# Attention in a language-model kernel: SyncE's fetches and turns in a new order, and ScalarE rounding all below-diagonal steps from the exponential

## The chip, the cores and the metric

The kernel runs as one program on one core of one Trainium2 chip. The metric is the time of one execution on the device in microseconds. A core has a tensor engine (PE), a vector engine (DVE), a scalar engine (ACT), GpSimd (POOL) and SyncE (SP), which here issues the transfers. Each engine goes through its own list of instructions in order; semaphores tie the lists together.

## The reference

The model is a token mixer of four layers, a layer norm, causal attention with 16 heads of size 64 over a latent of rank 128, a second layer norm and a routed feed-forward part with eight experts. The change is in the attention alone, on two sequences of 2048 tokens:

```python
latent_kv = x @ w_kv_down
kv = latent_kv @ w_kv_up
k, v = (kv[..., :HD], kv[..., HD:])
q = (x @ w_q).reshape(Bx, Tx, N_HEAD, HEAD_SIZE)
att = jnp.einsum('bqhd,bkhd->bhqk', q, k) * scale
att = jnp.where(causal, att, -jnp.inf)
att = jax.nn.softmax(att, axis=-1)
y = jnp.einsum('bhqk,bkhd->bqhd', att, v)
```

## The kernel before

The stages follow one another: token mixer, latent, attention, router, experts. In the attention a **job** is one head of one sequence; there are 32, g = 0 to 31, in rounds of four (two heads of two sequences, a pair of heads per round). The first seven rounds are the body of a loop, and the eighth is written out after it. A job -1 ahead of the loop only prepares job 0. A job with hh odd (1 or 3) is called odd here, one with hh even (0 or 2) even. Odd jobs are of the pair's second head (h = 1).

A job has 40 **steps**, one for each block of 128 keys by 512 queries at or below the diagonal: 4, 8, 12 and 16 steps for the four query blocks qb. Sixteen steps touch the diagonal; the other 24 are `BELOW`. Values are kept nearly exact by splitting each number in a rounded part (hi) and the rest (lo), in a format that TensorE multiplies in one pass. In each step TensorE does, for the step four ahead (`LAG`), two products that make scores in one of two PSUM banks (`ps_s`, L1347, L1348); then what the weave gives to this step; then for the step itself three products with the values (L1359, L1360, L1362). The scores already hold minus the row's maximum, which stands as one more row of the head's operands, `q_hm`.

For each step ScalarE takes the exponential to `e` (L1245). The rounded part `e_hi` is made in one of two ways. In two thirds of the below-diagonal steps (`ACT_ROUNDS`, 16 in a job) ScalarE takes the exponential of the same scores again with a rounding output (L1249), and GpSimd subtracts (`e_lo`, L1178). In the other 24 GpSimd rounds `e` (L1195; on the diagonal it masks first, L1191) and VectorE subtracts (L1327). TensorE may write a score bank again when the last reader is through: `scores_free` waits for the second exponential where there is one. The rings have five places for `e`, `e_hi` and `e_lo`.

The **weave** gives each step of job g its share of the preparation of job g + 1: projections of q and k (`proj`, odd jobs), of v (even jobs), the row maxima, 40 products of L1430 with VectorE's reductions (L1308, L1312), and, at the end of each query block of maxima, `max_end`: VectorE writes minus the maxima of four blocks of 128 rows to `minus_max` (L1320). Both ends of an odd job matter here. The operands of head 0 are in `q_both[0]`, `k_both[0]`, those of head 1 in `q_both[1]`, `k_both[1]`. In an odd job SyncE places head 0's from `parts` (place_first, at steps 2, 5, 8, 11, four transfers each, L1093 to L1100) and puts head 1's in memory (`second`, L1102). At step 0 of the even job that follows it fetches head 1's back (place_second, four times four transfers, L1110 to L1114). Maxima are wanted along a row while they are made along partitions, so SyncE **turns** them: out to memory in elements of four bytes (L1122), a wait for the landing, and back as one row (L1126), both at `max_end`. SyncE also stores the outputs at the ends of the query blocks (steps 3, 11, 23, 39; L1083, L1084).

TensorE waits at the first maximum of a query block for `placed` (the operands of job g + 1), and at the first score of a query block for `turned` (its maxima).

## Time and profile before

| | |
|---|---|
| median of 3 runs | 3594.92 us (3587.62 to 3598.60) |
| profiled execution | 3617.44 us, its span 3615.7 us |
| mean granted clock of TensorE | 0.924 |
| busy in the span | PE 3032.0, DVE 2389.7, POOL 1943.9, ACT 1696.7 us |
| L1245 exponentials | 1280, 682.9 us |
| L1249 second exponentials | 512, 305.0 us |
| L1178 splits on POOL | 512, 676.4 us |
| L1195 roundings on POOL | 768, 439.9 us |
| attention_max_row, at_minus_max out | 128 transfers of 2.0 KB |

A line of waits names the engine and line that waited, what released it, the total in us, how often, and the longest. A line of the timeline has the start, the duration, the engine and line, out<-in, the shape and, in brackets, the idle time before it with its releaser. SPq is SyncE issuing a transfer. PE durations overlap: full-size products start some 0.23 us apart at the full clock and last 0.39.

### The profile page before, as it was taken

How to read it: one execution, taken by the hardware profiler on the slowest of the kernel's cores; microseconds unless marked ns; L12 is line 12 of the kernel's file. 1: busy time of each engine (PE TensorE's matmuls, PEld its weight loads, DVE VectorE, ACT ScalarE, POOL GpSimd, SP SyncE). 2: the span in 40 equal slices, each digit the busy share in tenths (PEclk: the TensorE clock that was granted, in tenths of full speed). 3: DMA queues.
4: the chain of work that ended last, by engine and by line, in shares of the span. 5: the costliest groups of instructions: out<-in, count | busy, mean ns of one | idle time of the engine just before them, and what ended most of it. 6: DMA issues, size and time to landing. Idle time of an engine off the chain costs nothing. (4 is left out here: it accounts for less than half of the span.)

```text
span 3615.7 us, 56778 instructions
## 1 busy us (share of the span) xinstructions
PE 3032.0 (84%) x13750; PEld 2206.6 (61%) x13750; DVE 2389.7 (66%) x4706; ACT 1696.7 (47%) x3266; POOL 1943.9 (54%) x2455
## 2 busy tenths in 40 slices
PE   6999999997677987978978978978988978788387
PEld 4766777775355655656656656656656655466276
DVE  5888888886655656756756756756656656556654
ACT  4556555554244544544544544544544544500154
POOL 4556766565155655655655655655655645700054
PEclk8999999999788999999988988989999988889699
DMA  4000000000424324323323333233233223243144
GB/s 129 18 1 1 30 12 12 1 12 8 113 43 104 68 52 97 68 62 87 68 61 87 69 68 82 67 70 79 67 75 75 67 62 83 82 146 106 57 109 100
DMA packets 201111, 234.80 MB, mean 65 GB/s; under 512 B 93152, under 2 KB 125152, under 8 KB 196448
## 3 DMA queue, kind: packets, MB, share of 16 engines
q1 hardware_dynamic: 182624, 209.03, 23.7%
q0 software_dynamic: 7680, 12.72, 1.8%
q10 hardware_dynamic: 10496, 9.51, 0.8%
q14 instruction: 190, 1.56, 0.4%
q8 instruction: 121, 1.98, 0.3%
HBM read 113.09 MB, written 67.76 MB: 50 GB/s over the span
## 5 line engine op out<-in xcount | busy, mean ns | idle before, releaser
L1245 ACT ACTIVATE at_e<-at_ps_s 128x512 f32<-128x512 f32 (+3 forms) x1280 | 682.9, 535 | 790.3 <-PE at_ps_s L1348 717.2
L1178 POOL TENSOR_TENSOR at_e_lo<-at_e,at_e_hi 128x512 fp32r<-128x512 f32 x512 | 676.4, 1331 | 521.1 <-ACT at_e_hi L1249 495.4
L1430 PE MATMUL at_ps_m<-at_k_both,at_q_both 128*128 128x512 f32 (+3 forms) x1280 | 478.6, 400 | 310.9 <-DMA at_k_both<-attention_second 239.8
L1312 DVE TENSOR_REDUCE at_part_max<-at_ps_m 128x1 f32<-128x512 f32 x768 | 523.5, 686 | 177.4 <-PE at_ps_m L1430 172.0
L1327 DVE TENSOR_TENSOR at_e_lo<-at_e,at_e_hi 128x512 fp32r<-128x512 f32 (+3 forms) x768 | 506.0, 659 | 134.0 <-POOL at_e_hi L1195 131.6
L1308 DVE CUSTOM_DVE_ANT_0 at_ps_m<-at_ps_m,at_mask_qk 128x128 f32<-128x128 f32 (+3 forms) x512 | 253.1, 494 | 430.6 <-PE at_ps_m L1430 428.5
L1195 POOL TENSOR_SCALAR at_e_hi<-at_e 128x512 fp32r<-128x512 f32 (+3 forms) x768 | 439.9, 573 | 149.6 <-POOL at_e L1191 96.9
L1430 PEld LDWEIGHTS at_ps_m<-at_k_both,at_q_both 128*128 128x128 f32 x1280 | 247.4, 198 | 410.6 <-issue 286.5
L1347 PE MATMUL at_ps_s<-at_q_both,at_k_both 128*128 128x512 f32 (+3 forms) x1280 | 483.5, 378 | 14.8 <-ACT at_e_hi L1249 6.4
L1359 PE MATMUL at_ps_o<-at_e_hi,at_v_lo 128*66 128x512 f32 (+3 forms) x1280 | 492.5, 385 | 3.6 <-POOL at_e_hi L1195 3.6
L1348 PE MATMUL at_ps_s<-at_q_both,at_k_both 128*128 128x512 f32 (+3 forms) x1280 | 476.6, 372 | 0.0
L1362 PE MATMUL at_ps_o<-at_e_lo,at_v_hi 128*66 128x512 f32 (+3 forms) x1280 | 469.0, 366 | 1.3 <-DVE at_e_lo L1327 1.0
L1360 PE MATMUL at_ps_o<-at_e_hi,at_v_hi 128*66 128x512 f32 (+3 forms) x1280 | 468.2, 366 | 0.0
L470 DVE SCALAR_TENSOR_TENSOR tm_u<-tm_xin,tm_conv_w,tm_u 128x512 f32<-128x512 f32 x384 | 394.0, 1045 | 59.9 <-ACT tm_xin L350 50.8
L1347 PEld LDWEIGHTS at_ps_s<-at_q_both,at_k_both 128*128 128x128 f32 x1280 | 248.1, 194 | 117.2 <-ACT at_e_hi L1249 11.9
L1191 POOL TENSOR_SCALAR_AFFINE_SELECT at_e<-at_e 128x128 f32<-128x128 f32 x512 | 187.3, 366 | 237.0 <-ACT at_e L1245 170.8
L1249 ACT ACTIVATE at_e_hi<-at_ps_s 128x512 fp32r<-128x512 f32 x512 | 305.0, 596 | 0.0
L1348 PEld LDWEIGHTS at_ps_s<-at_q_both,at_k_both 128*128 128x128 f32 x1280 | 247.9, 194 | 39.7
L1360 PEld LDWEIGHTS at_ps_o<-at_e_hi,at_v_hi 128*66 128x66 f32 x1280 | 179.9, 141 | 104.2 <-issue 21.0
L324 POOL TENSOR_TENSOR tm_u<-tm_u,tm_gate 128x512 f32<-128x512 f32 x128 | 174.0, 1392 | 125.7 <-DVE tm_u L536 125.7
L1362 PEld LDWEIGHTS at_ps_o<-at_e_lo,at_v_hi 128*66 128x66 f32 x1280 | 179.5, 140 | 96.6 <-DVE at_e_lo L1327 5.5
L653 PE MATMUL tm_ring_d<-tm_w_out,tm_u 128*128 128x256 f32 x1024 | 227.2, 379 | 1.6 <-POOL tm_u L324 1.5
(234 smaller groups left out, 5205.5 us busy)
## 6 DMA issues: line engine op xcount, KB each, us to landing
attention_second<-at_parts SPq DMA_DIRECT2D x64, 512.0 KB, 5.4
at_q_both<-at_parts SPq DMA_DIRECT2D x64, 256.0 KB, 3.2
at_k_both<-at_parts SPq DMA_DIRECT2D x64, 256.0 KB, 3.6
at_q_both<-attention_second SPq DMA_DIRECT2D x64, 256.0 KB, 5.2
at_k_both<-attention_second SPq DMA_DIRECT2D x64, 256.0 KB, 5.9
attention_t<-at_o_sb SPq DMA_DIRECT2D x128, 128.0 KB
ro_o_slab<-attention_t SPq DMA_DIRECT2D x8, 2048.0 KB, 10.9
at_q_both<-at_parts SPq DMA_DIRECT2D x64, 128.0 KB, 3.1
```

The source lines that it names most:

```text
L470: dve.scalar_tensor_tensor(out=acc, in0=xin[:, c, j:j + BLK], scalar=conv_w[:, l, c, j:j + 1], in1=acc, op0=ALU.mult, op1=ALU.add).then_in ...
L1178: pool.tensor_tensor(e_lo[sn % E_RING][:, off:], e[sn % E_RING][:, off:], e_hi[sn % E_RING][:, off:].bitcast(F32), ALU.subtract).then_inc( ...
L1195: pool.tensor_scalar(e_hi[sn % E_RING][:, off:], e[sn % E_RING][:, off:], 1.0, 1.0, ALU.mult, ALU.mult).then_inc(e_rounded_pool.sem, 1)
L1245: act.activation(e[sn % E_RING][:, off:], ps_s[sn % S_RING][:, off:], ACT.Exp, scale=SCALE).then_inc(e_ready.sem, 1)
L1312: dve.tensor_reduce(part_max[:, i, u:u + 1], bank[:, 0:w], AX.X, ALU.max).then_inc(max_read.sem, 1)
L1327: dve.tensor_tensor(e_lo[sn % E_RING][:, off:], e[sn % E_RING][:, off:], e_hi[sn % E_RING][:, off:].bitcast(F32), ALU.subtract).then_inc(e ...
L1347: pe.matmul(out[:, off:], k_hh[h][:, keys], q_hl[h][:, queries], start=True, stop=False)
L1348: pe.matmul(out[:, off:], k_lo[h][:, keys], q_hm[h][:, queries], start=False, stop=True).then_inc(s_full.sem, 1)
L1359: pe.matmul(out[:, off:], v_lo[b][:, kc, h, :], e_hi[i][:, off:], start=(kc == 0), stop=False)
L1360: pe.matmul(out[:, off:], v_hi[b][:, kc, h, :], e_hi[i][:, off:], start=False, stop=False)
L1362: pe.matmul(out[:, off:], v_hi[b][:, kc, h, :], e_lo[i][:, off:], start=False, stop=(s in ENDS)).then_inc(pv_done.sem, 1)
L1430: pe.matmul(bank[:, 0:w], q_hl[hn][:, i * P:(i + 1) * P], k_hh[hn][:, u * QB:u * QB + w], start=True, stop=True).then_inc(max_full.sem, 1)
```

## The change

- TURN = 7. The turn is two parts now: `turn_out` at `max_end`, and `turn_in` seven steps later. Where these would lie beyond the job's end (the fourth query block) it is at step 6 of the next job.
- The fetch of head 1's operands moves from step 0 of the even job to step 36 (NS - LAG) of the odd job ahead of it, and waits for the scores of that odd job, `s_full.done(g)`, the last readers of what it overwrites.
- ScalarE makes `e_hi` in all 24 below-diagonal steps, and by a copy of `e`, for which it waits for its own `e_ready`. GpSimd's splits stay in the same 16 steps; in the other eight VectorE splits, as before.
- A score bank is free once `e_ready` says that the one exponential is through; `scores_free` goes.

```diff
--- before.py
+++ after.py
@@ -887,10 +887,11 @@
     JOBS = PAIRS * HEADS_PER_ROUND
     LAG = 4
     S_RING, E_RING, O_RING, M_RING = 2, 5, 2, 4
+    TURN = 7
     DIAGONAL = [kc >= KPQ * qb for qb, kc in STEPS]
     BELOW = [s for s in range(NS) if not DIAGONAL[s]]
-    ACT_ROUNDS = [s for n, s in enumerate(BELOW) if n % 3 != 2]
-    POOL_SPLITS = ACT_ROUNDS
+    ACT_ROUNDS = BELOW
+    POOL_SPLITS = [s for n, s in enumerate(BELOW) if n % 3 != 2]
     ON_DIAGONAL = [s for s in range(NS) if DIAGONAL[s]]
     assert NS % E_RING == 0 and NS % S_RING == 0 and NQB % O_RING == 0 and LAG < E_RING
 
@@ -991,12 +992,6 @@
                 return e_rounded_act.sem, e_rounded_act.done(g, so_far(s, ACT_ROUNDS))
             return e_rounded_pool.sem, e_rounded_pool.done(g, s + 1 - so_far(s, ACT_ROUNDS))
 
-        def scores_free(g, s):
-
-            if s % NS in ACT_ROUNDS:
-                return rounded(g, s)
-            return e_ready.sem, e_ready.done(g, s + 1)
-
         def projects_values(hh, rnd, runs):
 
             last = isinstance(rnd, int) and rnd == PAIRS - 1 and hh == HEADS_PER_ROUND - 2
@@ -1019,10 +1014,10 @@
                     at[n + n // 2 + 1].append(("low", n, n // 2))
                 for c in range(NQB):
                     at[3 * c + 2].append(("place", c, c))
+
+                    at[NS - LAG].append(("place_second", c, c))
                 ready = [3 * c + 6 for c in range(NQB)]
             else:
-
-                at[0] += [("place", c, c) for c in range(NQB)]
                 ready = [2 + c for c in range(NQB)]
             if projects_values(hh, rnd, runs):
                 for c in range(NQB):
@@ -1035,6 +1030,8 @@
                 at[s].append(("max", n, (i, u)))
                 if i % KPQ == KPQ - 1 and u == i // KPQ:
                     at[s].append(("max_end", u, u))
+                    if s + TURN < NS:
+                        at[s + TURN].append(("turned", u, u))
             return at
 
         def fills(todo):
@@ -1104,7 +1101,7 @@
             def place_second(g, hh, j, c):
                 t, cs = second[c], slice(c * QB, (c + 1) * QB)
                 own, other = slice(HD, P), slice(0, HD)
-                sp.wait_ge(s_full.sem, s_full.done(g - 1))
+                sp.wait_ge(s_full.sem, s_full.done(g))
                 sp.sem_inc(placing_begun, 1)
                 sp.wait_ge(kept[c].sem, kept[c].done(j))
                 sp.dma_start(q_both[1][own, :, cs].bitcast(F32),
@@ -1113,17 +1110,20 @@
                 sp.dma_start(k_both[1][other, 0, cs].bitcast(F32), t[:, K_HI, :]).then_inc(placed[c].sem, 16)
                 sp.dma_start(k_both[1][own, :, cs].bitcast(F32), t[:, K_HI:K_LO + 1, :]).then_inc(placed[c].sem, 16)
 
-            def turn(g, hh, c):
-
-                hn, cs = (hh + 1) % 2, slice(c * QB, (c + 1) * QB)
-                row = (1 - hn) * HD
+            def turn_out(g, c):
+
                 sp.wait_ge(max_step.sem, max_step.done(g + 1, c + 1))
-                sp.wait_ge(s_full.sem, s_full.done(g - 1))
-                sp.dma_start(max_row[0, cs].rearrange("(t p) -> p t", p=P),
+                sp.dma_start(max_row[0, c * QB:(c + 1) * QB].rearrange("(t p) -> p t", p=P),
                              minus_max[:, c * KPQ:(c + 1) * KPQ].bitcast(F32),
                              allow_slow_non_contiguous=True).then_inc(max_out[c].sem, 16)
-                sp.wait_ge(max_out[c].sem, max_out[c].done(g + 1))
-                sp.dma_start(q_hm[hn][row:row + 1, cs].bitcast(F32), max_row[:, cs]).then_inc(turned[c].sem, 16)
+
+            def turn_in(g, h, c):
+
+                cs, row = slice(c * QB, (c + 1) * QB), (1 - h) * HD
+                sp.wait_ge(s_full.sem, s_full.done(g - 2))
+                sp.sem_inc(placing_begun, 1)
+                sp.wait_ge(max_out[c].sem, max_out[c].done(g))
+                sp.dma_start(q_hm[h][row:row + 1, cs].bitcast(F32), max_row[:, cs]).then_inc(turned[c].sem, 16)
 
             def job(g, hh, rnd, more, runs):
                 if runs and hh == 1 and more and not isinstance(rnd, int):
@@ -1136,12 +1136,16 @@
                 j = rnd * B + (hh + 1) // 2
                 for s in range(NS):
                     for what, n, c in todo[s]:
-                        if what == "place" and hh % 2 == 1:
+                        if what == "place":
                             place_first(g, hh, j, c)
-                        elif what == "place":
+                        elif what == "place_second":
                             place_second(g, hh, j, c)
                         elif what == "max_end":
-                            turn(g, hh, c)
+                            turn_out(g, c)
+                        elif what == "turned":
+                            turn_in(g + 1, (hh + 1) % 2, c)
+                    if runs and s == TURN - 1:
+                        turn_in(g, hh % 2, NQB - 1)
                     if runs and s in ENDS:
                         store(g, hh, rnd, ENDS.index(s))
 
@@ -1246,8 +1250,9 @@
                                        scale=SCALE).then_inc(e_ready.sem, 1)
                         if sn in ACT_ROUNDS:
                             act.wait_ge(pv_done.sem, pv_done.done(g + on, sn + 1 - E_RING))
-                            act.activation(e_hi[sn % E_RING][:, off:], ps_s[sn % S_RING][:, off:], ACT.Exp,
-                                           scale=SCALE).then_inc(e_rounded_act.sem, 1)
+                            act.wait_ge(e_ready.sem, e_ready.done(g + on, sn + 1))
+                            act.activation(e_hi[sn % E_RING][:, off:], e[sn % E_RING][:, off:],
+                                           ACT.Copy).then_inc(e_rounded_act.sem, 1)
                     if runs and s in ENDS:
                         qb = ENDS.index(s)
                         act.wait_ge(pv_done.sem, pv_done.done(g, s + 1))
@@ -1342,7 +1347,7 @@
                     pe.wait_ge(turned[qb].sem, turned[qb].done(g))
                     pe.wait_ge(placed[qb].sem, placed[qb].done(g))
 
-                pe.wait_ge(*scores_free(g, s - S_RING))
+                pe.wait_ge(e_ready.sem, e_ready.done(g, s - S_RING + 1))
                 out = ps_s[s % S_RING]
                 pe.matmul(out[:, off:], k_hh[h][:, keys], q_hl[h][:, queries], start=True, stop=False)
                 pe.matmul(out[:, off:], k_lo[h][:, keys], q_hm[h][:, queries], start=False,
```

SyncE's list in the loop, from the end of hh = 1 (fourth query block's turn, the last store) to the start of hh = 2, before:

```order
L1122 DMA attention_max_row<-at_minus_max 128x4x1
L1126 DMA at_q_both<-attention_max_row 1x512
L1083 ISA
L1083 DMA attention_t<-at_o_sb 64x512
L1084 ISA
L1084 DMA attention_sums<-at_o_sb 1x512
L1072 ISA
L1072 DMA at_w_q<-in_w_q 128x256
L1073 DMA at_w_k<-in_w_k 128x128
L1107 ISA
L1109 ISA
L1110 DMA at_q_both<-attention_second 64x2x512
```

The first fetch (L1110) stands behind the turn's way out and in (L1122, L1126), a store and the loading of weights. Now the same place, from the third query block's way in, with the other rows of the sixteen fetches left out:

```order
L1126 DMA at_q_both<-attention_max_row 1x512
L1104 ISA
L1106 ISA
L1107 DMA at_q_both<-attention_second 64x2x512
L1109 DMA at_q_both<-attention_second 64x512
L1110 DMA at_k_both<-attention_second 64x512
L1111 DMA at_k_both<-attention_second 64x2x512
...
L1116 DMA attention_max_row<-at_minus_max 128x4x1
L1080 ISA
L1080 DMA attention_t<-at_o_sb 64x512
L1081 ISA
L1081 DMA attention_sums<-at_o_sb 1x512
```

The fetch (here L1107 to L1111) is ahead of the fourth way out (L1116) and of the store, and the fourth way in is not here at all but in the next job. ScalarE's list, three below-diagonal steps in a row in the loop's first job (at_e is the exponential, at_e_hi its rounded part, at_ps_s the scores), before:

```order
L1245 ACTIVATE at_e<-at_ps_s 128x512
L1248 REGISTER_ALU
L1249 ACTIVATE at_e_hi<-at_ps_s 128x512
L1242 REGISTER_ALU
L1244 REGISTER_ALU
L1245 ACTIVATE at_e<-at_ps_s 128x512
L1242 REGISTER_ALU
L1244 REGISTER_ALU
L1245 ACTIVATE at_e<-at_ps_s 128x512
L1248 REGISTER_ALU
L1249 ACTIVATE at_e_hi<-at_ps_s 128x512
```

and now, the first two of these steps:

```order
L1249 ACTIVATE at_e<-at_ps_s 128x512
L1252 REGISTER_ALU
L1254 ACTIVATE at_e_hi<-at_e 128x512
L1246 REGISTER_ALU
L1248 REGISTER_ALU
L1249 ACTIVATE at_e<-at_ps_s 128x512
L1252 REGISTER_ALU
L1254 ACTIVATE at_e_hi<-at_e 128x512
```

Each exponential is followed by a rounding, which now reads at_e, where two of three were followed by one that read the scores.

## Rows read from the trace of the kernel before

**Rows 1.** Waits: TensorE's (engine, line, releaser: us in total, times, longest).

```profile
PE at_ps_m L1430 <- DMA at_k_both<-attention_second: 239.8, 16, 16.7
PE at_ps_m L1430 <- DMA at_k_both<-at_parts: 51.4, 17, 5.3
...
PE at_ps_m L1430 <- DVE at_parts L1291: 16.5, 18, 2.5
...
PE at_ps_s L1347 <- ACT at_e_hi L1249: 6.4, 22, 0.3
...
PE at_ps_s L1347 <- DMA at_q_both<-attention_max_row: 4.0, 1, 4.0
```

**Rows 2.** Busy time by stretch: the attention, job 3, job 4.

```profile
core 0: us, PE busy (x) PEld busy (x) DVE busy (x) ACT busy (x) POOL busy (x), PEclk, DMA share, GB/s
1001.40:3137.90 2136.50, 1819.03 (x8471) 1296.47 (x8469) 1324.33 (x2804) 1056.08 (x2095) 1279.81 (x1784) 0.93 0.32 71
1209.80:1272.70 62.90, 58.59 (x262) 39.70 (x261) 43.14 (x92) 34.09 (x68) 39.31 (x55) 1.00 0.40 93
1272.70:1342.60 69.90, 55.72 (x277) 41.96 (x276) 40.45 (x90) 32.40 (x64) 40.67 (x59) 0.88 0.27 54
```

**Rows 3.** Waits of SyncE.

```profile
SPq L1126 <- DMA attention_max_row<-at_minus_max: 1093.3, 125, 10.9
```

**Rows 4.** Timeline of the seam of jobs 3 and 4, SyncE and TensorE.

```profile
1267.32 0.27 PE L1348 MATMUL at_ps_s<-at_q_both,at_k_both 128*128 128x128 f32 x1
...
1271.68 0.38 SPq L1122 DMA_DIRECT2D attention_max_row<-at_minus_max  x1
...
1274.64 0.39 PE L1348 MATMUL at_ps_s<-at_q_both,at_k_both 128*128 128x512 f32 x1
...
1280.41 0.21 SPq L1126 DMA_DIRECT2D at_q_both<-attention_max_row  x1
...
1282.62 0.65 SPq L1110 DMA_DIRECT2D at_q_both<-attention_second  x1
...
1289.21 0.79 PE L1430 MATMUL at_ps_m<-at_k_both,at_q_both 128*128 128x128 f32 x2 [14.18 <-DMA at_k_both<-attention_second]
```

**Rows 5.** The fetches of line 1114 alone.

```profile
DMA to landing us min/median/max: 4.4/5.9/10.4
```

**Rows 6.** Busy time in 16 half-rate stretches, the first, and the sum of all.

```profile
1008.10:1025.20 17.10, 5.96 (x19) 4.79 (x20) 2.92 (x10) 2.16 (x4) 2.10 (x3) 0.50 0.64 144
...
sum 266.30, PE 76.12 PEld 62.03 DVE 36.51 ACT 29.44 POOL 22.69; mean PE 4.76 PEld 3.88 DVE 2.28 ACT 1.84 POOL 1.42
```

**Rows 7.** The same for ten shorter half-rate stretches.

```profile
sum 44.40, PE 40.42 PEld 23.34 DVE 23.78 ACT 14.64 POOL 12.19; mean PE 4.04 PEld 2.33 DVE 2.38 ACT 1.46 POOL 1.22
```

**Rows 8.** Waits of GpSimd and ScalarE.

```profile
POOL at_e_hi L1195 <- POOL at_e L1191: 96.9, 497, 0.2
...
ACT at_parts L1230 <- DMA attention_second<-at_parts: 145.2, 28, 9.4
```

**Rows 9.** ScalarE's groups by shape: count, busy us, mean ns, idle before.

```profile
L2192 ACT ACTIVATE ex_w_dn_hi<-ex_w_dn 128x512 fp32r<-128x512 f32 x24 | 13.4, 638 | 0.0
...
L356 ACT ACTIVATE tm_w_in_hi<-tm_done 128x512 fp32r<-128x512 f32 x16 | 8.8, 622 | 3.3 <-DMA tm_done<-in_w_in 3.3
```

**Rows 10.** Timeline of TensorE and ScalarE in job 4.

```profile
1298.12 0.39 PE L1347 MATMUL at_ps_s<-at_q_both,at_k_both 128*128 128x512 f32 x1
...
1309.93 0.40 PE L1347 MATMUL at_ps_s<-at_q_both,at_k_both 128*128 128x512 f32 x1
...
1316.56 0.40 PE L1347 MATMUL at_ps_s<-at_q_both,at_k_both 128*128 128x512 f32 x1
...
1317.30 0.60 ACT L1245 ACTIVATE at_e<-at_ps_s 128x512 f32<-128x512 f32 x1 [0.70 <-PE at_ps_s L1348]
...
1317.79 0.59 ACT L1249 ACTIVATE at_e_hi<-at_ps_s 128x512 fp32r<-128x512 f32 x1
...
1332.38 0.39 PE L1347 MATMUL at_ps_s<-at_q_both,at_k_both 128*128 128x512 f32 x1
```

## The prediction

> **What bounds the kernel now.** I read the waits of TensorE first, then busy time and clock by stretch, then SyncE's own waits, then the timeline of one seam between two jobs. A job is one head of one batch: 40 steps, 32 jobs from 1001.4 to 3137.9 us. "Odd" jobs (h = 1) project and place the next batch, "even" ones (h = 0) go before a fetch-fed head.
>
> In the attention TensorE is the bound, and it is short of data at one place. The reader should see in [rows 1] that 239.8 us of its idle time are 16 waits of about 15 us, all of the row-maximum products (L1430) for the head's operands fetched from attention_second, one in each even job. Another 51.4 us stand in 17 waits for operands placed from at_parts and 16.5 us behind the halves that VectorE makes. All else in attention is small: 6.4 us for ScalarE's second exponential and 4.0 us for a turned maximum. [rows 2] gives the pace: an odd job took 62.9 us with PE 58.6 busy at clock 1.00, the even one after it 69.9 us with PE 55.7 busy at 0.88. ScalarE is busy 34.1 and 32.4 us of these, GpSimd 39.3 and 40.7, VectorE 43.1 and 40.4: none is near the span.
>
> Why the fetch is late stands in [rows 3] and [rows 4]. SyncE spent 1093.3 us in 125 waits (8.7 us each) between a maximum's way out to memory and its way back in, and whatever is queued behind waits too. At the seam of jobs 3 and 4 the last scores of the odd job began on TensorE at 1267.32 and took 0.27, so q_both[1] and k_both[1] could be overwritten from 1267.6. But SyncE sent the fourth maximum out at 1271.68, brought it in at 1280.41, stored an output and issued the first fetch at 1282.62. TensorE had put its last score product before the need in at 1274.64 and began the maximum at 1289.21, 6.6 us after that first issue, having idled 14.18 us.
>
> **The change, part by part.**
> *The fetch at step 36 of the odd job.* The 16 transfers stay 16 of 0.6 us each; only their place in SyncE's queue moves, past the fourth maximum's two transfers and the last store. Ahead of them are the third maximum's return (step 31), long issued. So they begin at 1267.6 plus about 0.2, and 6.6 us later, at 1274.4, the first quarter is there; the need is at 1274.64 + 0.23 = 1274.87, taking one product's pitch. The wait shrinks from 14.2 to about nothing. The bounds: the fourth transfer of a quarter is issued 1.98 us after the first and lands 4.4 to 10.4 us later (median 5.9) [rows 5], so the quarter is there between 1274.2 and 1280.2, 0.7 us early to 5.3 late. I take the median and leave 0.5 us a seam: 239.8 - 16 x 0.5 = **231.8 us**. The other three quarters follow 2.7 us apart; they are needed from steps 5, 12 and 23 on, so they are hidden.
>
> *The clock.* After each such stall the granted clock is still 0.50 while work has resumed. The 16 half-rate stretches that go with these stalls hold 76.12 us of PE busy time [rows 6], which at the full rate is half: **38 us**. The lower bound is 0 (should the stalls remain and the clock fall as before), the upper 38.
>
> *The turn cut in two.* The return is issued 7 steps after the way out, or at step 6 of the next job for the fourth quarter, and SyncE no longer stands there. In an odd job the first placing came late for that reason: its quarters now go out as soon as their halves are ready. Of 51.4 + 16.5 = 67.9 us [rows 1] I keep a third for the start-up job, whose first placing nothing delayed, and for what VectorE itself takes: **45 us** gained. Between nothing and 67.9 are the bounds. The shorter half-rate stretches hold 40.42 us of PE busy time [rows 7]; two of the ten belong to code after the loop. Half of the other eight's, less a little: **15 us**. ScalarE's 145.2 us of waits for the store to attention_second [rows 8] shrink also, and cost TensorE nothing by themselves.
>
> What is queued behind the fetch now is the fourth maximum's way out: 16 issues of 0.65 us make 10.5 us, so it leaves at about s + 11, s being the end of the last scores, and at 9 to 11 us (8.7 in [rows 4]) is back out at s + 22; its return is in by s + 25. TensorE needs it for the scores of step 20 of the even job. From 1267.6 plus 7.3 for steps 36 to 2 and 18 steps of 1.3 us that is s + 30.6. A cover of about 5 us; once that is gone the loss is one for one, 16 times.
>
> *ScalarE rounds from e.* It does 24 copies a job where it did 16 second exponentials: 8 x 32 = 256 more instructions. A copy from SBUF took 622 to 638 ns, the second exponential from PSUM 0.59 us [rows 9, 10]. The pair before starts 0.49 us apart [rows 10] since nothing stands between them. Now the copy waits for its own engine's e_ready. ScalarE waiting for itself is nowhere in the trace; the nearest row is GpSimd waiting for its own result, 96.9 us in 497 times, 0.195 us [rows 8]. I take 0.2, between 0 and 0.3. A below-diagonal step then costs ScalarE 0.60 + 0.20 + 0.62 - 0.10 (the copy still overlaps the next exponential) = 1.32 us, within 1.12 and 1.54 (0.30, 0.64, no overlap). TensorE takes 15.82 us for the 12 below-diagonal steps 20 to 32 (1316.56 to 1332.38) and 11.81 for the eight before (1298.12 to 1309.93) [rows 10]. ScalarE needs 12 x 1.32 + 0.5 for the output copy = 16.3 and 8 x 1.32 + 0.5 + 2 x 0.5 for two v roundings = 12.1. Both are a little over TensorE's, by 0.5 and 0.3 us. But TensorE comes back to a score bank two steps later, 2.7 us after the scores, and the exponential is out 1.1 us after them: 1.6 us of slack, refilled in the diagonal steps. So TensorE stays the bound; I charge 0.3 us a job, **10 us lost**. The waits of 6.4 us for the second exponential and 4.0 for the turned maximum go: **10 us**. GpSimd loses 8 roundings a job, 256 of some 0.6 us, off the path.
>
> The Trainium skill bears on this (ScalarE: Activation LUTs, What ACT_TABLE_LOAD costs): an ACTIVATE with immediate scale and bias takes 186 ns plus 0.833 ns per element, and back-to-back ones overlap by some 93 ns. It speaks against the change, since a wait between the two of a pair forfeits one overlap. By it the pair would be an estimated 613 + 195 + 613 - 93 = 1.33 us, and the sum above would be the same within 0.01 us a step; the row before agrees, 0.49 us from start to start at 0.60 each.
>
> **The sum.** 231.8 + 38 + 45 + 15 + 10 - 10 = 330 us, off the profiled execution's 3617.44: 3287. That execution was 22.5 us above the median of the runs shown, 3594.92; off the median it is **3265 us**, my forecast. Its own range, by the bounds of placing and clock, is 3235 to 3295.
>
> **The rivals.**
> (a) *The fetch is still late.* For: the cover is 0.5 us, and one landing was 10.4 us; the store of the last output and, later, the fourth maximum run beside it. Against: the median is 5.9, and nothing else is in flight at step 36. If it is 4 us late each time the clock falls too: 16 x (4 + 1) = 80 us, 3345.
> (b) *ScalarE becomes the bound.* For: 16.3 against 15.8. With 1.54 us a step the twelve exceed by 12 x 1.54 + 0.5 - 15.8 - 1.6 = 1.6 us and the eight by 0.4: 2 us a job, 64 us, less the 10 charged: 3319. Against: ScalarE is busy only half the time, and diagonal steps let it catch up.
> (c) *Slower.* The same mechanism, at the price where it eats all: over the twenty steps of the two long runs a job exceeds TensorE by 20 x P + 0.5 + 1.5 - 15.8 - 11.8 - 2 x 1.6 = 20 x P - 28.8 us for a step of P. The gain of 330 and the 10 charged are 10.6 us a job, reached at P = 1.97, a self-wait of 0.85 us; from there on the kernel is slower, and at a wait of 1.1 us (P = 2.22, 15.6 us a job, 499 in all) it takes 3265 - 10 + 499 = 3754. For: the wait is unseen. Against: 0.195 us for GpSimd's.
> (d) *The change doesn't do what it says*: the freed TensorE is held by GpSimd or VectorE instead, since the stall is where they caught up. They need 40.7 and 40.4 us of an even job that would last 52.5; in odd jobs, which have no such rest, TensorE waits for neither. If so half of the fetch's gain, 116 us, comes back: 3381.
>
> **How the numbers follow.** The forecast has 0.74, (a) 0.11, (b) 0.09, (c) 0.03, (d) 0.03. The range 3230 to 3335 holds the forecast and most of (b) and leaves out (c), (d) and the worse half of (a). A difference of 0.3%, 11 us, is what a measurement can tell; of all cases only (c) is slower: faster 0.96, same 0.01, slower 0.03.
>
> **What would show it.** The 239.8 us row should fall under 20, the even job should take 52 to 54 us and the odd one 59 to 60.5, with the clock 1.00 in both; SyncE's waits of 8.7 us before the return should be all but gone; no wait of TensorE for turned maxima; the copy should start 0.7 to 0.9 us after its exponential starts, and 0.49 us before its successor. The prediction is wrong if TensorE waits for at_e or at_e_hi of ScalarE in each below-diagonal run, or if L1347 waits for attention_max_row at step 20.

## The result, and the profile after

| | before | after |
|---|---|---|
| median | 3595.15 us (3587.62 to 3598.60, 4 runs) | 3386.17 us (3382.88 to 3390.93, 4 runs) |
| profiled execution, span | 3617.44, 3615.7 us | 3384.19, 3382.4 us |
| mean granted clock | 0.924 | 0.953 |

The ratio is 0.9422 (95% interval 0.9403 to 0.9442). The change gains 209 us where 330 were forecast; 3386 lies above the range. The direction was right, the size was not. The difference is in the attention. Its busy time by stretch, after: the whole, then jobs 3, 4 and 5 (columns as in [rows 2]):

```profile
999.60:2899.70 1900.10, 1794.32 (x8467) 1274.86 (x8465) 1271.78 (x2807) 1252.22 (x2351) 1107.73 (x1532) 0.98 0.39 80
...
1178.40:1244.00 65.60, 59.00 (x262) 39.84 (x261) 42.47 (x93) 40.54 (x76) 35.64 (x50) 0.99 0.52 116
1244.00:1298.10 54.10, 54.10 (x277) 40.86 (x276) 38.29 (x88) 38.26 (x72) 34.15 (x47) 0.98 0.20 39
1298.10:1356.70 58.60, 57.97 (x263) 39.70 (x262) 40.98 (x91) 40.50 (x76) 34.13 (x46) 1.00 0.51 113
```

Against [rows 2] the attention lost 236.4 us: 211.7 of TensorE's idle time (317.5 to 105.8) and 24.7 of its busy time. Jobs 4 and 5 are what was forecast, 54.1 and 58.6 us. Job 3, the last of a round of the loop, is not: 65.6. Where the idle time is left stands in TensorE's waits after (the answer to [rows 1]; between them are rows of other stages):

```profile
PE at_ps_s L1352 <- ACT at_e L1249: 37.3, 30, 4.1
PE at_ps_s L1352 <- DMA at_k_both<-attention_second: 32.1, 6, 6.1
...
PE at_ps_m L1435 <- DVE at_parts L1296: 23.1, 30, 2.1
...
PE at_ps_m L1435 <- DMA at_k_both<-at_parts: 7.6, 9, 2.4
...
PE at_ps_m L1435 <- DMA at_k_both<-attention_second: 5.2, 2, 4.8
```

The 239.8 us of the fetch are 5.2. But two waits of the score product (L1352) are new, 37.3 and 32.1 us. The second has the name of the fetch, six times, once at the end of each of six rounds. The timeline of the loop's seam, jobs 3 and 4, shows what it is (the answer to [rows 4]):

```profile
1234.31 0.27 PE L1353 MATMUL at_ps_s<-at_q_both,at_k_both 128*128 128x128 f32 x1
...
1234.76 0.65 SPq L1107 DMA_DIRECT2D at_q_both<-attention_second  x1
...
1238.73 0.22 PE L1367 MATMUL at_ps_o<-at_e_lo,at_v_hi 128*66 128x128 f32 x1
...
1243.12 0.66 PE L1352 MATMUL at_ps_s<-at_q_both,at_k_both 128*128 128x512 f32 x1 [4.17 <-DMA at_k_both<-attention_second]
...
1247.38 0.39 PE L1435 MATMUL at_ps_m<-at_k_both,at_q_both 128*128 128x128 f32 x2
```

The first fetch is issued 0.2 us after the last scores of the odd job end, as forecast, and the first maximum at 1247.38 waits for nothing (here the idle time ahead of it would have hidden a late landing). But the first score product of the loop's next round stands idle for 4.17 us, and it does not read the fetched data: it belongs to the head that is running. Its duration of 0.66 us beside 0.39 goes with the lower clock that follows: 0.50 was granted from 1243.3 to 1246.7.

SyncE's wait for a way out is half as long in all, not gone (the answer to [rows 3]), and ScalarE's waits for transfers, with gaps that have no releaser ("remote"):

```profile
SPq L1126 <- DMA attention_max_row<-at_minus_max: 546.7, 92, 9.6
```

```profile
ACT at_parts L1234 <- DMA attention_second<-at_parts: 69.3, 19, 5.5
...
ACT at_o_sb L1261 <- DMA attention_sums<-at_o_sb: 31.1, 10, 5.2
...
ACT at_v_hi L1239 <- remote: 20.7, 5, 4.6
```

A piece of job 6 shows where the larger part of the 37.3 us comes from (SyncE, ScalarE, TensorE):

```profile
1362.71 0.53 SPq L1116 DMA_DIRECT2D attention_max_row<-at_minus_max  x1
...
1363.44 1.36 SPq L1080 DMA_DIRECT2D attention_t<-at_o_sb  x1
...
1375.23 0.59 ACT L1261 ACTIVATE at_o_sb<-at_ps_o 66x512 f32<-66x512 f32 x1 [4.13 <-DMA attention_sums<-at_o_sb]
...
1376.37 0.79 PE L1352 MATMUL at_ps_s<-at_q_both,at_k_both 128*128 128x512 f32 x1 [2.55 <-ACT at_e L1249]
```

Job 5's last store is issued behind sixteen fetches and a way out. ScalarE can use its buffer, for the output copy of step 11, about 12 us later, and TensorE waits behind ScalarE. This chain stands behind seven of the 30 waits, 20.0 of the 37.3 us; another 6.7 us, in five, follow ScalarE's "remote" gaps at L1239. Of the stores that were issued less than 10 us behind a way out, the last semaphore update came a median 2.9 us after the issue before the change (62 of 128 stores) and 8.9 us after it (95): before, SyncE let each way out land before it issued a store. The last store of an odd job went from 2.3 to 10.3 us.

ScalarE's pairs, job 6 (the answer to [rows 10]) and the group of all copies (to [rows 9]):

```profile
1358.12 0.60 ACT L1249 ACTIVATE at_e<-at_ps_s 128x512 f32<-128x512 f32 x1
1358.81 0.63 ACT L1254 ACTIVATE at_e_hi<-at_e 128x512 fp32r<-128x512 f32 x1
1359.35 0.58 ACT L1249 ACTIVATE at_e<-at_ps_s 128x512 f32<-128x512 f32 x1
```

```profile
L1254 ACT ACTIVATE at_e_hi<-at_e 128x512 fp32r<-128x512 f32 x768 | 485.5, 632 | 73.4 <-ACT at_e L1249 3.4 <-PE at_ps_o L1367 0.4
```

### The profile page after: what moved, and what is told of

Same layout as the page of the kernel before. It is cut to its first block and busy times, and to the rows that moved or that the text cites. A ratio compares the mean times of both kernels' runs of the same rounds, so it can differ in the third digit from the quotient of the medians.

```text
span 3382.4 us, 57899 instructions
## 1 busy us (share of the span) xinstructions
PE 3009.9 (89%) x13750; PEld 2187.9 (65%) x13750; DVE 2335.5 (69%) x4706; ACT 1892.9 (56%) x3522; POOL 1771.1 (52%) x2199
## 5 line engine op out<-in xcount | busy, mean ns | idle before, releaser
L1182 POOL TENSOR_TENSOR at_e_lo<-at_e,at_e_hi 128x512 fp32r<-128x512 f32 x512 | 660.9, 1301 | 525.5 <-ACT at_e_hi L1254 465.3
L1249 ACT ACTIVATE at_e<-at_ps_s 128x512 f32<-128x512 f32 (+3 forms) x1280 | 670.6, 528 | 356.1 <-PE at_ps_s L1353 310.2
L1332 DVE TENSOR_TENSOR at_e_lo<-at_e,at_e_hi 128x512 fp32r<-128x512 f32 (+3 forms) x768 | 453.9, 591 | 193.9 <-POOL at_e_hi L1199 96.3
L1352 PE MATMUL at_ps_s<-at_q_both,at_k_both 128*128 128x512 f32 (+3 forms) x1280 | 483.5, 378 | 71.1 <-ACT at_e L1249 37.3
L1254 ACT ACTIVATE at_e_hi<-at_e 128x512 fp32r<-128x512 f32 x768 | 485.5, 632 | 73.4 <-ACT at_e L1249 3.4
L1435 PE MATMUL at_ps_m<-at_k_both,at_q_both 128*128 128x512 f32 (+3 forms) x1280 | 467.9, 392 | 45.9 <-DVE at_parts L1296 23.1
L1352 PEld LDWEIGHTS at_ps_s<-at_q_both,at_k_both 128*128 128x128 f32 x1280 | 245.0, 191 | 187.3 <-ACT at_e L1249 66.5
L1199 POOL TENSOR_SCALAR at_e_hi<-at_e 128x512 fp32r<-128x512 f32 (+3 forms) x512 | 278.9, 545 | 99.9 <-POOL at_e L1195 95.4
```

Source lines behind the costliest of these rows:

```text
L1182: pool.tensor_tensor(e_lo[sn % E_RING][:, off:], e[sn % E_RING][:, off:], e_hi[sn % E_RING][:, off:].bitcast(F32), ALU.subtract).then_inc( ...
L1249: act.activation(e[sn % E_RING][:, off:], ps_s[sn % S_RING][:, off:], ACT.Exp, scale=SCALE).then_inc(e_ready.sem, 1)
L1254: act.activation(e_hi[sn % E_RING][:, off:], e[sn % E_RING][:, off:], ACT.Copy).then_inc(e_rounded_act.sem, 1)
L1332: dve.tensor_tensor(e_lo[sn % E_RING][:, off:], e[sn % E_RING][:, off:], e_hi[sn % E_RING][:, off:].bitcast(F32), ALU.subtract).then_inc(e ...
L1352: pe.matmul(out[:, off:], k_hh[h][:, keys], q_hl[h][:, queries], start=True, stop=False)
L1435: pe.matmul(bank[:, 0:w], q_hl[hn][:, i * P:(i + 1) * P], k_hh[hn][:, u * QB:u * QB + w], start=True, stop=True).then_inc(max_full.sem, 1)
```

## The experiments

They ran in five groups, each on a chip of its own and with before beside it: e1 to e4; e5, e6, e7 and e9; e8, e10 and e11; e12, e16, e17 and e18; e14 and e15. Before took 3625 to 3637 us there (medians). The changed kernel was run again in one group, as e12:

> The changed kernel itself, unchanged, on the chip of the experiments, where before takes 3629 to 3637 us instead of 3595: with it the other runs here are compared directly. If this chip stretches both alike, its ratio is 0.942 as on the first chip; the parts of the earlier runs that hold the changed order (e1 at 3417 in one run, e2 at 0.9404, e5 at 0.9362) let expect 0.940 to 0.946.

Its ratio is 0.9413 (0.9388 to 0.9438), where it was 0.9422 on the first chip. All ratios below are to before of the same group. Kernels of one group can be compared directly; across groups a comparison rests on the chips' stretching all kernels alike, as they did these two times. The waits differ more than the ratios do, e12 has

```profile
PE at_ps_s L1352 <- ACT at_e L1249: 60.1, 38, 7.5
PE at_ps_s L1352 <- DMA at_k_both<-attention_second: 34.0, 6, 6.1
```

where the first chip had 37.3 and 32.1. Line numbers move by a few from kernel to kernel.

**Whose gain is it?** e2 undoes ScalarE's part, e3 SyncE's.

```diff
-    ACT_ROUNDS = BELOW
-    POOL_SPLITS = [s for n, s in enumerate(BELOW) if n % 3 != 2]
+    ACT_ROUNDS = [s for n, s in enumerate(BELOW) if n % 3 != 2]
+    POOL_SPLITS = ACT_ROUNDS
```

> SyncE's new order alone; ScalarE takes the second exponential in 16 steps and GpSimd rounds in 8, as before. Theory 1 (the gain is all the fetch's and the turns', the copies neither gain nor cost much): ratio to the kernel before 0.940 to 0.950, about 3390 us, with the six waits at the loop's seam and ScalarE's waits for the store of the last output in even jobs just as in the changed kernel. Rival (ScalarE's copies cost what is missing, 120 us against the 3265 forecast): about 3270 us, ratio 0.91.

> ScalarE's copies alone, with SyncE's old order. Theory 1: TensorE stays bound by the fetch; the exponential and its copy start 0.69 us apart and ScalarE needs 1.22 us a step by the trace of the changed kernel, less than TensorE's 1.38: time within 0.5% of before, 3580 to 3605 us. Rival (copies cost): over 3640 us, with new waits of L1347 or its like for at_e.

e2: 0.9404 (0.9372 to 0.9436); e3: 1.0004 (0.9993 to 1.0015). SyncE's order brings the whole gain; the copies, alone or on top of it, change nothing that can be told. The waits of the score product in e2, then TensorE's in e3:

```profile
PE at_ps_s L1357 <- ACT at_e L1255: 55.4, 30, 4.9
...
PE at_ps_s L1357 <- ACT at_e_hi L1259: 21.4, 34, 2.6
...
PE at_ps_s L1357 <- issue: 1.0, 6, 0.2
```

```profile
PE at_ps_m L1425 <- DMA at_k_both<-attention_second: 216.3, 16, 18.4
...
PE at_ps_s L1342 <- issue: 20.8, 6, 3.8
```

This was the surprise. With the order alone there is no wait at the loop's seam (1.0 us in six). With the copies alone there is one, 3.5 us each time, and the fetch's wait right behind it is shorter by about as much (216.3 us against 239.8 in [rows 1], measured on the first chip). So it came with ScalarE's part of the change, and there the fetch wait took it up, which would explain why e3 is no slower than before. e2, which I had expected to show it too, is no faster for lacking it: TensorE waits there 21.4 us for the second exponential, 7.2 for GpSimd's rounding and 6.9 for VectorE's split.

**Is the seam's wait one for data?** e1 gives the fetch semaphores of its own, so that nothing at this place waits for it.

```diff
+        placed2 = [steps(f"at_placed2{c}", PLACES) for c in range(NQB)]
-                sp.dma_start(k_both[1][own, :, cs]...).then_inc(placed[c].sem, 16)
+                sp.dma_start(k_both[1][own, :, cs]...).then_inc(placed2[c].sem, 16)
```

> The changed kernel waits 32.1 us in 6 times (about 5.5 us each) at the first score product of step 0 at the loop's seam (job 3 to 4, 7 to 8, ...), and the profile names the landing of the fetch from attention_second, which shares the semaphore placed with the placing of head 0. Here the fetch has semaphores of its own, so that this product can't wait for the fetch; nothing else differs. Theory 1 (the wait is no wait for data: TensorE refills its instructions after the branch back, while 16 transfers of the fetch are under way): the six waits stay, 4 to 6 us each, under another name, and the time stays within 0.3% of the changed kernel's 3386. Theory 2 (the shared count makes the product wait for the second quarter of the fetch): the six waits go, and with them some 32 us plus 12 us of half clock: about 3340 us.

Its single run took 3417 us, where e12 took 3413 on another chip, and the wait is there under the name "issue", that is, for nothing in the profile:

```profile
PE at_ps_s L1357 <- issue: 35.6, 7, 6.0
```

It is no wait for data; the name in the changed kernel's row was only the last thing that had landed.

**Traffic or the jump back?** e9 leaves the fetch at the loop's seam where it was before; e8 writes the loop out.

```diff
-                    at[NS - LAG].append(("place_second", c, c))
+                    if hh < HEADS_PER_ROUND - 1:
+                        at[NS - LAG].append(("place_second", c, c))
```

```diff
-            with nc.Fori(0, PAIRS - 1, engines=(eng.engine,), hint_back_edge=True) as rnd:
+            for rnd in range(PAIRS - 1):
```

> As the changed kernel, but at the loop's seam alone (after every fourth job) the fetch stays where it was before the change, at the start of the even job; at the seams inside the loop's body it is at step 36 as changed. Theory 1 (TensorE's 4.2 to 6.1 us at the loop's seam come from the fetch's traffic delaying its instructions): these waits fall under 1.5 us each (32 to 36 us in all to under 10), while the old wait for the fetch at step 2 of jobs 0, 4, 8, ... comes back with 10 to 14 us each (7 or 8 times, 80 to 110 us): ratio 0.955 to 0.968. Rival (the jump back costs this whatever the queues hold): the waits of 4 to 6 us stay beside the old ones, ratio 0.965 to 0.978. In before's trace the loop's seams show no such wait, which is for theory 1, but there the old wait directly behind it could have hidden it.

> As the changed kernel, but the loop over the rounds of four jobs is written out, so no engine jumps back; instructions are fetched in a straight line. Theory 1 (the 4.2 to 6.1 us that TensorE waits at step 0 after each loop seam are the jump back, some 3.4 of them whatever the queues hold and the rest from the fetch's traffic): these waits (32.1 us in the changed kernel, 34.2 in e5 and e6) fall under 6 us in all, odd jobs before a loop seam fall from 65 to 67 us to 59 to 63, and the half-rate stretches behind the seams go with them: ratio 0.925 to 0.935. Rival (the wait belongs to the place in the program, where the fetch's 16 transfers start at an odd job's end, not to the jump): the waits stay at 25 to 35 us, ratio 0.940 to 0.944. A third way: without the loop every instruction comes from memory once in a straight line as it did anyway, but ScalarE's and VectorE's gaps of 3 to 5 us without a releaser (at jobs 0 and 2 of every second round) stay.

e9: 0.9544 (0.9518 to 0.9570), with this row, and the old fetch wait back (61.6 us):

```profile
PE at_ps_s L1355 <- issue: 20.1, 6, 3.6
```

3.4 us stay at each seam with no fetch in flight, where 5.4 to 5.7 are there with it. Both of my theories missed: most of the wait is there without the fetch. That the fetch's traffic adds the rest is likely and not shown, since half the traffic (e6, below) left it as it was. e8: 0.9306 (0.9281 to 0.9331). The seam's waits are gone (one of 1.1 us is left), so they belong to the jump back, and odd jobs ahead of a former seam take 58 to 62 us. Against the changed kernel's 0.9413, in another group, that is 39 us.

**Why did the change bring it?** The lists of TensorE's instructions tell. The three value products of a diagonal step, before and after:

```
L1358 REGISTER_ALU
L1359 MATMUL at_ps_o<-at_e_hi,at_v_lo 66x384 [waits at_e_rounded_pool]
L1360 MATMUL at_ps_o<-at_e_hi,at_v_hi 66x384
L1362 MATMUL at_ps_o<-at_e_lo,at_v_hi 66x384 [waits at_e_split_dve]
```

```
L1363 REGISTER_ALU
L1364 MATMUL at_ps_o<-at_e_hi,at_v_lo 66x384 [waits at_e_rounded_pool]
L1365 MATMUL at_ps_o<-at_e_hi,at_v_hi 66x384
L1366 REGISTER_ALU
L1367 MATMUL at_ps_o<-at_e_lo,at_v_hi 66x384 [waits at_e_split_dve]
```

Before, ScalarE's roundings and GpSimd's splits were the same steps, and so were GpSimd's roundings and VectorE's splits. Their counters reached the same numbers, and one register held both targets. Now the sets differ and so do the numbers: the loop's body has 1569 instructions of TensorE where it had 1505, and the 64 more are all register instructions (e2 has 1505, e3 1569). The profile pages show more instruction blocks being fetched (packets, MB, share), in e2 and then in the changed kernel:

```profile
q8 instruction: 121, 1.98, 0.3%
```

```profile
q8 instruction: 126, 2.06, 0.4%
```

e17 gives the changed kernel its shared numbers back (1509 instructions; VectorE's program gets 19 shorter too), e16 takes them from e2 (1601); the events waited for are the same.

```diff
-                                           ALU.subtract).then_inc(e_split_pool.sem, 1)
+                                           ALU.subtract).then_inc(e_split_pool.sem, 1 + (BELOW.index(sn) % 3 == 0))
-                                           ALU.mult).then_inc(e_rounded_pool.sem, 1)
+                                           ALU.mult).then_inc(e_rounded_pool.sem, 1 + skipped(sn))
```

```diff
-        e_split_dve = steps("at_e_split_dve", NS - len(POOL_SPLITS))
+        e_split_dve = steps("at_e_split_dve", NS - len(POOL_SPLITS), 150)
```

> As the changed kernel, but GpSimd counts its roundings and splits so that the targets of the waits for them are the same numbers as those of the waits beside them, as they were before the change: TensorE's program is 4 instructions longer than before's instead of 64, and the waits are for the same events. Theory 1 (length of TensorE's program): the loop-seam waits (32.1 us in 6) go to under 6 us in all, odd jobs ahead of a loop seam take 59 to 62 us instead of 65 to 67, and the time is 30 to 50 us below the changed kernel's: ratio 0.928 to 0.935. Rival (copies or the first exponential's wait): they stay, ratio as e12 within 0.002.

> As e2 (SyncE's new order, ScalarE's second exponential as before), but the counter of VectorE's splits starts 150 higher, so that the waits for it need register targets of their own: TensorE's program grows by 96 register instructions (ScalarE's by 3), and nothing else changes. e2 shows no wait of TensorE at the loop's seam, the changed kernel and the copies alone, whose TensorE program is 64 register instructions longer than e2's, show one of 3.4 to 6.2 us each time. Theory 1 (the seam's wait comes with the length of TensorE's program, which decides how much of the loop body must be fetched anew at the jump back): the seam waits of 3 to 6 us appear (20 to 40 us in 6 or 7), ratio 0.949 to 0.956. Rival (it comes with ScalarE's copies or with the score product's wait for the first exponential): none appear, ratio 0.938 to 0.943.

e17: 0.9337 (0.9310 to 0.9365), 0.8% below e12 in the same group. At the score products no wait for the fetch is left, only one of 3.7 us under "issue". Part of what went stands elsewhere: the first maxima wait 16.7 us in 14 times for the fetch, six of them at the loop's seams, where e12 has 6.4 in 2. e16: 0.9352 (0.9321 to 0.9383), with

```profile
PE at_ps_s L1357 <- issue: 12.7, 6, 2.3
```

The wait appears at all six seams where register instructions are added to TensorE's loop, and goes where they are taken out, so it comes with them. Whether by their number or by where they put the rest of the program is not separated, and the size does not follow the number: 2.1 us with 96 more, 3.5 to 5.7 with 64. That TensorE waits for its own instructions fits all of this, but no row shows it directly. e16's ratio lies below both of its ranges. It is 0.6% below e12 in the same group, about the 21 us that separate their seam waits. Against e2 the intervals overlap and the groups differ, so what the added instructions cost in all is open.

**The late stores.** e5 issues an odd job's last way out behind its last store and after the seam; e6 also moves the third and fourth quarter of the fetch there; e7 lets ScalarE issue the stores.

```diff
                         elif what == "max_end":
+                            if hh % 2 == 0 or c < NQB - 1:
                                 turn_out(g, c)
...
+                if hh % 2 == 0:
+                    for c in range(2, NQB) if more else []:    # e6 alone
+                        place_second(g, hh, j, c)
+                    turn_out(g - 1, NQB - 1)
```

> As the changed kernel, but the last way out of each odd job (the fourth turn_out, 512 elements of 4 bytes) is issued after that job's last store and after the seam, no longer ahead of the store. Theory 1 (a way out holds back every transfer that is issued behind it by 9 to 10 us, whatever else is queued): the store behind the fetch lands 3 to 5 us after its issue, ScalarE's waits 'at_o_sb <- attention_sums' (31.1 us in 10 in the changed kernel's trace) go to under 5, TensorE's score waits for ScalarE's exponential (37.3 us in 30) fall by 15 or more, an even job's mean falls from 57.5 to about 56 us, and the time is 20 to 45 us below the changed kernel's: on this chip, where the changed kernel's ratio of 0.942 stands for, 0.930 to 0.937. Theory 2 (the 16 transfers of the fetch themselves hold the store back, the way out does not matter): the waits stay at 25 to 35 us and the ratio at 0.940 to 0.944. The loop-seam waits of 4.2 to 6.1 us at step 0 stay by both.

> As e5, and the third and fourth quarter of the fetch move from step 36 of the odd job to the start of the even job, ahead of the way out there: 8 transfers ahead of the seam and 8 behind it. They are needed at steps 12 and 23, so no TensorE wait for them comes up (under 5 us in all), where the same two quarters issued behind a way out cost 222 us. Theory 1 (TensorE's wait of 4.2 to 6.1 us at the loop's seam is its instructions coming late, because the fetch's traffic delays them): with half the traffic ahead of the seam these six or seven waits fall from 32 to 36 us in all to 10 to 25 us, ratio 0.926 to 0.935. Rival (their lateness has nothing to do with the fetch's traffic): they stay at 30 to 36 us, ratio as e5 within 0.002.

> As the changed kernel, but ScalarE issues the two output stores of each stage itself, right after its copy, on its own queue; SyncE keeps fetches and turns in the changed order. Theory 1a (what holds transfers back behind a way out is the order within SyncE's own rings): a store on another ring passes the way out and lands 3 to 5 us after its issue, ScalarE's waits for attention_sums (31.1 us) go to under 5 us, and the ratio is 0.930 to 0.938. Theory 1b (the 16 DMA engines themselves are held by the way out's 4-byte elements whatever the ring): stores land 9 to 12 us after issue as now, the waits stay at 25 to 35 us, ratio 0.940 to 0.945. [...]

e5: 0.9362 (0.9341 to 0.9382), within theory 1's range, though ScalarE's wait for stores only halved, 22.5 us where e12 has 44.9, and TensorE's for ScalarE is still 53.8 us. e6: 0.9278 (0.9255 to 0.9301), in theory 1's range but not by theory 1: the seam's 34.2 us stay with half the traffic ahead of it, as its rival had it. What went is elsewhere: ScalarE waits for no store, and jobs 6, 14 and 22 take 53.3 us. Yet 36.5 us of TensorE's waits for ScalarE are left, so stores were only a part of them. e7: 0.9525 (0.9499 to 0.9551), above both ranges.

In e7 the waits for stores are gone too, but not because a store on another queue passes a way out. Of its stores issued less than 10 us behind a way out, the last update came a median 9.5 us after the issue, just as in e12, which is how theory 1b had it. What differs is the place of the odd jobs' last store: ScalarE issues it when its copy is done, no longer behind the sixteen fetches and the way out in SyncE's queue, and it lands after a median 5.1 us (10.8 in e12, 8.7 in e5, 4.5 in e6). And issuing the two transfers of a store costs ScalarE some 1.5 us each time that it shows:

```profile
ACT at_e L1247 <- issue: 79.1, 51, 4.5
```

**A spread fetch.** e4 leaves only the first quarter at step 36 and puts the others at steps 1, 5 and 13 of the even job.

```diff
-                    at[NS - LAG].append(("place_second", c, c))
+                at[NS - LAG].append(("place_second", 0, 0))
+                for c, s in ((1, 1), (2, 5), (3, 13)):
+                    at[s].append(("place_second", c, c))
```

> The changed kernel, but only the first quarter of the fetch at step 36 of the odd job; the second, third and fourth at steps 1, 5 and 13 of the even job (wanted at steps 5, 12 and 23), so that the fourth maximum's way out and the last store of outputs are issued some 8 us earlier, and little traffic is under way when the engines branch back. Theory 1 (what is missing is the burst of 16 fetches: the refill at the loop's seam, and ScalarE's output copy at step 11 that waits for the last store, which stands behind fetch and way out): the six waits at the seam shrink under 2 us each, ScalarE's waits for attention_sums (31.1 us in 10) go, half clock at the seams goes: 50 to 90 us less than the changed kernel, 3300 to 3340 us, ratio 0.918 to 0.929. Rival (the missing time is elsewhere: projections of the odd jobs, v in the even ones): within 15 us of 3386.

0.9924 (0.9897 to 0.9951), a miss that shows the mechanism best:

```profile
PE at_ps_m L1437 <- DMA at_k_both<-attention_second: 222.1, 26, 16.1
```

The moved quarters are queued right behind ways out. The seam's waits stayed as well (24.6 us in 5 under "issue", 19.1 in 2 under the fetch's name), though I had them under 2 us each. SyncE and TensorE in job 2:

```profile
1153.88 0.39 SPq L1118 DMA_DIRECT2D attention_max_row<-at_minus_max  x1
...
1156.33 0.60 SPq L1113 DMA_DIRECT2D at_k_both<-attention_second  x1
...
1169.68 0.79 PE L1437 MATMUL at_ps_m<-at_k_both,at_q_both 128*128 128x512 f32 x1 [8.12 <-DMA at_k_both<-attention_second]
```

The quarter's last transfer is issued 2.5 us after the way out, and TensorE can use it 13.4 us after that issue, where the landing took 5.9 us in the median of [rows 5].

**What a way out costs.** e11 turns 128 of a quarter's 512 maxima, out and in; the others are left out.

```diff
-                             minus_max[:, c * KPQ:(c + 1) * KPQ].bitcast(F32),
+                             minus_max[:, c * KPQ:c * KPQ + 1].bitcast(F32),
```

> As the changed kernel, but each turn moves the negated maxima of the first 128 queries of a quarter alone: 128 elements of 4 bytes on the way out and 512 bytes on the way in, a quarter of both (the maxima of the other 384 queries are left out). Theory 1 (the way out's time goes by its number of 4-byte elements, and it holds everything issued behind it): a way out takes 3 to 5 us instead of 9 to 10, SyncE's waits for it (546.7 us in 92) fall under 250, ScalarE's waits for a store and for the kept parts (31.1 and 69.3 us) fall under 10 and 40, TensorE's waits for ScalarE (37.3) under 20, ratio 0.928 to 0.936. Rival (a fixed latency of any transfer to memory and back, whatever its elements): SyncE's waits stay above 450 us and the ratio at 0.939 to 0.944. The loop-seam waits stay by both.

0.9184 (0.9168 to 0.9200), more than either theory had, yet not by theory 1: SyncE's waits stay (524.7 us), and the last update of a way out came a median 8.4 us after its issue where 512 elements took 9.1 (9.9 in e12). Within these sizes the latency is nearly fixed. ScalarE's waits for stores stay too (31.8 us). What went are the gaps without a releaser, on ScalarE and VectorE, and most of ScalarE's 69.3 us (20.7 left). That the gaps are instructions coming late is my reading of the trace (ScalarE's come at jobs 0 and 2 of every second round), not shown; nor was the effect of fewer short elements separated from that of the return row's being shorter too.

**Together.** e18 is e6 with e17's counts, e10 is e6 with the loop written out, e14 is e10 with e11's short turn, e15 is e10 with ScalarE as before the change.

> e6 (fetch in two halves, the odd jobs' last way out behind the stores) with e17's shared counts, the loop kept. By theory 1 the seam waits (34.2 us in e6) go, and it comes to e10's level or a few us above: 0.909 to 0.918. By the rival it stays at e6's 0.926 to 0.930.

> e6 (fetch in two halves, the last way out of odd jobs behind the stores) and e8 (the loop written out) together. If both gains are of their own, its ratio is e6's less what e8 brings on the changed kernel: 0.910 to 0.922. If what holds the seam in e6 is traffic after all and not the jump, 0.925 to 0.930.

> e10 (0.9104) with e11's short turn: each turn moves the maxima of 128 of a quarter's 512 queries, the others are left out. e11 took 86 us off the changed kernel's ratio although SyncE's waits for the way out hardly fell (524.7 against 546.7 us) and a way out still landed 8.7 us after its issue (10.1 before). Theory A (the 512 elements of 4 bytes disturb the first transfers of the next head and the fetching of instructions, and a share of this is left in e10: 21.7 us of waits for VectorE's parts, 9.4 for the placed keys, gaps of ScalarE and VectorE without a releaser): ratio 0.895 to 0.905. Theory B (e10's order has already taken out what the way outs cost): 0.907 to 0.912.

> e10 with ScalarE as before the change: its second exponential for two thirds of the steps below the diagonal, GpSimd rounds the rest, the score product waits for the rounding. It tells what the copies are worth once the stalls are gone. If the copies free TensorE from the waits for ScalarE's second pass and for GpSimd (21.4 and 7.2 us in e2, 0 in e10), and nothing else: ratio 0.914 to 0.922. If they are worth nothing, as alone on the old order (1.0004): 0.908 to 0.913.

e18 0.9200 (0.9174 to 0.9227), e10 **0.9104** (0.9078 to 0.9129, 3304.52 us), e14 0.8963 (0.8946 to 0.8981), e15 0.9136 (0.9121 to 0.9151). e18 lies just above its first range, e15 between its two. e10 computes all and beats both kernels; times the first chip's 3595 us its ratio would be an estimated 3273 us, inside the range that was forecast for the change. Attention in e10 and in e14:

```profile
994.70:2817.10 1822.40, 1767.19 (x8469) 1258.29 (x8467) 1289.34 (x2808) 1252.38 (x2351) 1098.60 (x1533) 1.00 0.41 82
```

```profile
998.40:2769.10 1770.70, 1754.16 (x8468) 1255.91 (x8466) 1285.14 (x2807) 1255.23 (x2351) 1100.60 (x1533) 1.00 0.39 85
```

In e14, which leaves out three quarters of the maxima, TensorE is idle for 16.5 us, the mean granted clock is 1.00, and an even job takes 53.1 and an odd one 58.6 us: the pace that was forecast. Whether the copies are worth anything there is not shown: e10 is 0.3% below e15, but the intervals overlap and the groups differ.

## Why the prediction missed

- **The fetch's wait, 231.8 us: right.** It went from 239.8 to 5.2. The issue 0.2 us after the last scores was as worked out, and rival (a) did not happen. The cover is as thin as it was said to be: six of the sixteen landings stand behind a seam wait, and without that wait (e17) TensorE waits for the fetch at all six seams, 1.0 us in the mean.
- **Odd jobs' placing, 45 us: nearly right.** 51.4 + 16.5 became 7.6 + 23.1, 37 gained.
- **The clock, 38 + 15 us: twice too large.** PE busy time in half-rate stretches fell from 76.12 + 40.42 [rows 6, 7] to 62.86 in 15 stretches:

```profile
sum 75.20, PE 62.86 PEld 46.48 DVE 18.90 ACT 36.94 POOL 22.23; mean PE 4.19 PEld 3.10 DVE 1.26 ACT 2.46 POOL 1.48
```

  Half of the difference is 26.8 us. I took the stretches to go with the old waits and did not ask whether new ones would bring their own; the waits at the seams and behind ScalarE did. In e14, without them, the granted clock is 1.00 in the attention.
- **No new wait: the step that failed.** The sum has no term for what comes late next, but for a charge of 10. There were two. The seam's 32.1 us come with 64 register instructions and the jump back, a by-product of ScalarE's part that the instruction lists of the two programs showed beforehand; I costed that part by ScalarE's time alone. Of the 37.3 us behind ScalarE (3.2 before) 20.0 come from stores queued behind ways out and fetches; the other 17 are in part ScalarE's gaps without a releaser, whose cause stays open. I had followed the fourth maximum behind the fetch, but not the store behind both, nor who waits for the store.
- **"SyncE no longer stands there", "all but gone": wrong.** 546.7 of 1093.3 us stay. TensorE never waited for a turned maximum, as said.
- **ScalarE's step, 1.32 us: 1.22 measured.** Copy 0.63; it starts 0.69 after its exponential, a self-wait of 0.09 and not 0.2, and the next exponential starts 0.54 after the copy. The Trainium skill (ScalarE: Activation LUTs, What ACT_TABLE_LOAD costs) had led to an estimate of 1.33 from 186 ns and 0.833 ns per element; the measurement decides, and it is lower. Rivals (b) and (c) did not happen: TensorE's long run in job 4 kept its pace, 15.8 us for steps 20 to 32. Nor did (d): e14 shows GpSimd and VectorE keeping up at 53.1 us. That (d) had 3381 us, next to the 3386 measured, is luck.
- **The range.** The bounds given for the terms are wider than the range said to follow from them: with nothing gained at the placing and nothing by the clock the sum gives 3363 us, not 3295. By the median landing of [rows 5] the quarter is there at 1275.7, 0.8 us late where 0.5 was left. Even so 3386 lies beyond, since the missing terms are waits that the sum did not have.
- **The run's own time.** Between the profiled executions the gain is 233 us, between medians 209. I took the 22.5 us of before's profiled execution to be there after the change too, and they were not: its profiled execution was 2 us below the median.

The sum closes so, between the profiled executions. Forecast were 277 us of waits (231.8 + 45 + 10 - 10) and 53 of clock, 330. Of the waits 234.6 + 37.2 + 10.4 (second exponential, turned maximum) went and 32.1 + 34.1 came, 216, where the idle time fell by 211.7; of busy time 24.7 went; 236.4 together. The forecast missed the median by 121 us: 61 of waits, 28 of clock, 24 of the run's own time, and 8 of small rows and of other stages.

## What to carry to other kernels

When a stall goes, price what stood in its shadow: here a wait at the loop's jump back, and the stores that used to follow a landed transfer. Compare the lists of instructions of both programs on every engine, also on those whose work doesn't change, since counters that stop agreeing add register instructions. Ahead of a transfer that someone waits for, look for a slow one issued shortly before it, on any queue, not only for SyncE's standing still.

## What was unexpected of the hardware

- 64 register instructions more in TensorE's loop brought a wait of 3.5 us at each of six jumps back (e3), and of 5.4 with sixteen transfers in flight; taking 60 of them out again removed it (e17).
- A way out of 512 elements of 4 bytes took a median 9.1 us to its last semaphore update, one of 128 elements 8.4. Stores issued less than 10 us behind one landed after 8.9 us, where they had taken 2.9 when the way out had landed first, and on another queue no sooner (9.5 us in e7 and in e12).
- ScalarE's wait for its own last result cost 0.09 us; the two transfers of a store, issued by ScalarE itself, cost it about 1.5 us each time it showed (79.1 us in 51).
- A wait at a seam bore the name of a transfer that it had nothing to do with.
